# Second attention: the maxima of two neighbouring PSUM banks in one VectorE instruction

**Profiler page.** One profiled execution on the slowest core, in us unless ns is written; L12 is line 12 of the kernel. 1 busy time (PEld: TensorE's weight loads), 2 busy tenths in 40 slices (PEclk: granted clock), 3 DMA queues, 4 the chain that ended last, 5 costly groups with the idle time before them and its releaser, 6 DMA issues. The chain is left out here.

```text
span 1801.4 us, 39931 instructions
## 1 busy us (share of the span) xinstructions
PE 1663.4 (92%) x9512; PEld 726.8 (40%) x9653; DVE 1341.7 (74%) x2803; ACT 1061.4 (59%) x1767; POOL 153.3 (9%) x488
## 2 busy tenths in 40 slices
PE   7999995997777999999999999999999999999976
PEld 3686883445443333333333333333333333332224
DVE  5656556456998899799799889979979988992025
ACT  2221112225663777777777777777777777778961
POOL 0000003002223000000000000000000000000110
PEclk9999997998998999999999999999999999999985
DMA  8531100110000000000000000000000000000000
GB/s 261 191 147 74 73 1 27 32 42 24 23 9 17 0 0 0 1 0 0 0 0 0 0 0 0 0 0 0 0 0 0 0 0 1 0 0 1 0 0 12
DMA packets 31650, 42.22 MB, mean 23 GB/s; under 512 B 4469, under 2 KB 27834, under 8 KB 30714
## 3 DMA queue, kind: packets, MB, share of 16 engines
q1 hardware_dynamic: 31610, 41.69, 6.9%
HBM read 41.16 MB, written 0.52 MB: 23 GB/s over the span
## 5 line engine op out<-in xcount | busy, mean ns | idle before, releaser
L1566 ACT ACTIVATE x_probs<-banks 128x512 f32<-128x512 f32 (+1 forms) x1530 | 847.4, 629 | 283.9 <-PE banks L1457 235.0
L1614 DVE TENSOR_REDUCE x_cmax<-banks 128x401 f32 x1792 | 895.5, 567 | 101.7 <-PE banks L1443 99.9
L1443 PE MATMUL banks<-kT,qa 128*128 (+1 forms) x1792 | 544.2, 335 | 15.9 <-issue 9.5
L1457 PE MATMUL banks<-x_qb,kT 128*128 128x512 bf16 (+1 forms) x1515 | 549.7, 382 | 8.3 <-ACT x_probs L1566 6.3
L1471 PE MATMUL banks<-x_probs,x_vt 128*32 128x512 f32 (+1 forms) x3264 | 436.0, 604 | 1.1 <-ACT x_probs L1566 1.1
L1457 PEld LDWEIGHTS banks<-x_qb,kT 128*128 (+2 forms) x1632 | 154.0, 97 | 468.9 <-issue 314.8
L1443 PEld LDWEIGHTS banks<-kT,qa 128*128 (+1 forms) x1792 | 174.8, 98 | 178.7 <-issue 59.6
L1414 POOL COPY x_vt<-v_nat 128x36 f32 (+1 forms) x408 | 88.1, 217 | 1067.0 <-PE banks L1471 1066.5
L1214 DVE TENSOR_REDUCE cmax<-banks 128x512 f32 (+2 forms) x208 | 129.6, 665 | 13.5 <-PE banks L1058 12.5
L496 ACT ACTIVATE a_pr<-a_ms,a_nmax 128x6404 f32<-128x6404 f32 x8 | 45.1, 5641 | 148.4 <-DVE a_nmax L393 148.4
L326 PE MATMUL banks<-a_pT,a_ctx 128*128 128x128 f32 (+1 forms) x816 | 109.7, 278 | 4.7 <-DVE a_pT L420 4.7
(11 more groups left out here) (234 smaller groups left out, 918.9 us busy)
## 6 DMA issues: line engine op xcount, KB each, us to landing
a_ms<-in_fside_1xSxS_dram SPq DMA_DIRECT2D x6, 3202.0 KB, 10.5
a_ms<-in_fside_1xSxS_dram SPq DMA_DIRECT2D x10, 512.0 KB, 4.5
a_chunk<-in_ctx_dram SPq DMA_DIRECT2D x12, 256.0 KB, 3.8
p_chunk<-in_ctx_dram SPq DMA_DIRECT2D x12, 256.0 KB, 2.8
a_ms<-in_fside_1xSxS_dram SPq DMA_DIRECT2D x1, 1154.0 KB, 5.6
m_w<-in_L_ffn_w_gate_dram SPq DMA_DIRECT2D x16, 64.0 KB, 1.9
m_w<-in_L_ffn_w_up_dram SPq DMA_DIRECT2D x16, 64.0 KB, 2.0
m_w<-in_L_ffn_w_down_dram SPq DMA_DIRECT2D x16, 64.0 KB, 1.9
```

The lines of the kernel that those rows point to most:

```text
L1443: pe.matmul(ps[MAXB + j % MB][:, 0:PN], qa_flat[:, bass.ds(row * P, P)], kT_flat[:, bass.ds((hg * 2 + half) * NK + min(j * PN, NK - PN), PN)],
L1457: pe.matmul(ps[banks[s % len(banks)]][0:rows, :], kT_flat[:, bass.ds((hg * 2 + h // 2) * NK + kt * P, rows)], qb[:, qh, h, :], start=True, ...
L1566: nc.scalar.activation(probs[0:rows, s % PB:s % PB + count, :], big[0:rows, bank:bank + count, :], ACT.Exp).then_inc(probs_ready, count)
L1614: nc.vector.tensor_reduce(cmax[:, bass.ds(row, 1), j:j + 1].rearrange("p r j -> p (r j)"), ps[MAXB + j % MB][:, 0:PN], AX_X, ALU.max).then ...
```

**Timings so far.**

- time, median of 3: 1801.45 us (1799.75 to 1804.95)
- profiled execution's own time (span): 1801.4 us
- TensorE busy: 1663.4 us, 92%
- VectorE busy: 1341.7 us, 74%
- ScalarE busy: 1061.4 us, 59%
- TensorE busy in 900 to 920 us: 19.87 us
- VectorE busy in 900 to 920 us: 18.17 us
- ScalarE busy in 900 to 920 us: 13.96 us
- granted TensorE clock in 900 to 920 us: 1.00

**Task.**

```python
qh = (q @ Wq.T + bq).reshape(B, Nq, H, D).transpose(0, 2, 1, 3)
kh = (k @ Wk.T + bk).reshape(B, Nkv, H, D).transpose(0, 2, 1, 3)
vh = (v @ Wv.T + bv).reshape(B, Nkv, H, D).transpose(0, 2, 1, 3)
attn = jax.nn.softmax(jnp.einsum('bhqd,bhkd->bhqk', qh, kh) * scale, axis=-1)
out = jnp.einsum('bhqk,bhkd->bhqd', attn, vh)
out = out.transpose(0, 2, 1, 3).reshape(B, Nq, C)
return out @ Wo.T + bo
```

**Modification.**

`maxima` loops over pairs of pieces. It waits for both, reduces `[128, 2, 401]` from two neighbouring banks into two columns of `x_cmax`, and then adds 2 to the semaphore that gives banks back. TensorE's code is as it was.

```diff
             def maxima(u):
                 with dve.Fori(0, ROWS) as row:
-                    for j in range(PIECES):
-                        dve.wait_ge(piece_ready, ((u - 1) * ROWS + row) * PIECES + j + 1)
+                    for j in range(0, PIECES, 2):
+                        dve.wait_ge(piece_ready, ((u - 1) * ROWS + row) * PIECES + j + 2)
                         nc.vector.tensor_reduce(
-                            cmax[:, bass.ds(row, 1), j:j + 1].rearrange("p r j -> p (r j)"),
-                            ps[MAXB + j % MB][:, 0:PN], AX_X, ALU.max).then_inc(piece_maxed, 1)
+                            cmax[:, bass.ds(row, 1), j:j + 2].rearrange("p r j -> p (r j)"),
+                            big[:, MAXB + j % MB:MAXB + j % MB + 2, 0:PN], AX_X, ALU.max).then_inc(piece_maxed, 2)
                 dve.wait_ge(piece_maxed, u * ROWS * PIECES + MB)
                 split_maxima(u, cmax)
```

**Outcome.** New time over old: 1.0938, so slower.

The changed kernel takes 1973.62 us (1971.8 to 1976.18, 4 runs); the kernel before took 1803.2 us (1799.75 to 1807.98, 4 runs) beside it. The ratio is 1.0938, 95% interval 1.0913 to 1.0963: slower by 9.4%. The profiled execution's span is 1972.8 us against 1801.4 us, 171.4 us more.

The account below looks back on a forecast made before the run. TensorE was taken to set the pace, delayed by late-returning banks: 1.5 us a row over 112 rows is 170 us, plus 2 us for the units' first pieces. Forecast 1972 us, 1935 to 2005 in 8 of 10; slower: 96%.

Parts of the forecast that it names:

- the way back: From the end of VectorE's maxima to the start of the TensorE piece reusing the bank: 0.155 us, from one place.
- What bounds the part: Where the change acts, TensorE sets the pace with hardly an idle moment; VectorE, about nine tenths busy, follows.
- VectorE's saving: In the maxima, VectorE saves some 0.1 us a pair, which gives nothing back in kernel time.
- The time until a bank comes back: From a pair's second piece to reuse of its first PSUM bank: 0.47 + 0.96 + 0.155, about 1.58 us.
- Where it bites: TensorE waits in three places of a row: first tile 0.24 us, second 0.64, third 0.64; 1.5 us a row.
- How often: The row loss of 1.5 us recurs in 112 rows (1792 pieces): 170 us.
- the first pieces of a unit: At the start of the seven units, waits of the first pieces add 2 us in all.
- The other side: Not slower if a pair's maxima were done and signalled within 0.94 us: near 1785 us; faster by over 0.3%: 2%.
- the wait that goes: In the not-slower case, only piece 11's existing wait in the first tile would go: about 0.15 us a row.

**Why the prediction was right, and where its terms were off.**

The part of the kernel in question works in rows. A row is sixteen matmuls of 401 columns ("pieces"), each into the next of four PSUM banks, whose maxima VectorE then takes; it is spread over three key tiles, each of which ends with the matmuls that weigh the values, about 1 us of them.

The main cause: the change makes PSUM banks come back later to TensorE, which sets the pace. From the start of a pair's second piece to the reuse of its first bank 1.61 us pass (0.48 until VectorE starts, 0.99 for the 802 columns, 0.14 back to TensorE; 1.53 in one place, where the way back took only 0.06), and in three places of a row the order of matmuls leaves less than that, 0.94 us in two of them and 1.15 us in the other. TensorE stands still for 1.60 us a row more than before, and 8.82 us a row became 10.42.

- **What bounds the part.** I took TensorE as the pace and VectorE, nine tenths busy, as a follower. Right. VectorE's maxima shrank from 895.5 to 852.0 us and it brought nothing; cut to a quarter, with the maxima taken of only 40 columns a bank, they brought 21 us, all of it from one wait of 0.19 us a row. I had put VectorE's saving at 0.1 us a pair; it was (895.5 - 852.0) / 896 = 0.05 us, which changes nothing in the sum.
- **The time until a bank comes back** (from the start of a pair's second piece to the reuse of its first bank). Forecast 1.58 us, out of 0.47, 0.96 and 0.155; measured 1.61 us, since the instruction took 0.99 us. I had worked the 0.96 us out from 567 ns for 401 columns and 665 ns for 512, but 665 ns is a mean over several shapes: the instructions of 512 columns alone took 687 ns, and by them 802 columns come to 1.00 us. The causal test: with the maxima taken one bank at a time but still only after both pieces the time was 1.20 us and the kernel took 1883.46 us (one run); with the pair over only 40 columns a bank it fits in the 0.94 us and the kernel took 1784.49 us, below the 1805.38 us of the kernel before.
- **Where it bites.** I named the first tile of a row with 0.24 us, the second and third with 0.64 each. Measured 0.32, 0.68 and 0.60 us. In the first tile the two pieces after the wait start 0.23 us apart, not 0.17 (two merged matmuls of 0.33 us took 0.56). In the third the piece started only 0.06 us after the maxima ended, 0.14 to 0.15 in the others; the last section has what the trace shows of it. The other reuses, with the weighing of about 1 us between, showed no wait.
- **How often.** This step was mis-sized. I counted 112 full rows. But in each of the seven units, sixteen rows each, the last row has no pieces of a next row, so only its first tile waits. The waits then come to 7 x (16 x 0.32 + 15 x (0.68 + 0.60)) = 170.2 us and 7 x 0.32 = 2.2 us for the first pieces of a unit: 172 us, and from the first piece to the last the kernel took 172.3 us longer. I counted about 9 us of waits that don't exist, and took each row 0.08 us too small, 9 us in all. My terms give 1801.45 + 172, about 1973.5 us, of which I made 1972. That this stands so close to the 1973.62 us measured is owed to two errors that cancel; the mechanism was right, the last microseconds were luck.
- **The other side.** I held that the kernel would end near 1785 us if the pair's maxima fitted in 0.94 us. They didn't, but with the pair cut to 40 columns a bank they did, and the kernel took 1784.49 us. Here too the last microseconds are luck: I took 0.15 us a row for the wait that goes, it was 0.19, and the kernel before took 1805.38 us beside it, not 1801.45.

Could it have been something else? Not the clock: the granted clock was 1.00 in the same stretch before and after. Not a slower TensorE: a piece took 335 ns before and 337 after on average. Not a fixed price of reading two banks at once: when TensorE sent the pieces in twos, one pair instruction instead of two single ones cost 71 us (1887.62 against 1816.66) instead of 170, with the same instructions on VectorE.

Two places of the Trainium skill bear on it. The Trainium skill, "Perfetto Trace Analysis", section "Optimizing Scalar/DVE Operations", says that grouping into larger operations can help throughput if the engine is saturated. No run here has VectorE as the pace, so none tests that; the trace shows the other case. VectorE was busy 18.17 of 20 us but did not set the pace, three pair instructions in a row followed each other at (2.83 - 0.99) / 2 = 0.92 us against 2 x 0.485 = 0.97 us for single ones ((2.99 - 0.565) / 5 = 0.485 us each), and that saving reached nobody. The Trainium skill, "VectorE: DVE Perf Modes", section "The TRN2 errata", puts an operation from PSUM at 120 cycles and, without a faster mode, one for each element, at 0.96 GHz, by which I estimate 0.96 us for 802 elements and 0.54 us for 401. Measured were 0.99 and 0.565 us, which decide.

**What to carry to other kernels.**

Before merging two operations that free buffers, compare two times: from the start of the group's last producer to the reuse of its first buffer (hand-over, whole operation, hand-over back), and what the pacing engine has to do in between. Take the second at its shortest place in the order, not on average: a row without waits took 8.63 us for sixteen pieces (with the maxima of only 40 columns a bank), so three pieces on average 1.62 us, which would just have done for 1.61, but the stretches without the 1 us weighing between left 0.94 us. A busy share of 90% on an engine that does not set the pace is no reason to make its work cheaper at the price of latency.

**What the runs showed of the hardware.**

- Maxima from PSUM took 242 ns for 80 columns of two banks, 565 ns for 401 of one and 993 ns for 802 of two: about 1.0 to 1.07 ns a column and some 0.15 us fixed. A straight line through the two times over two banks gives 576 ns for 401 columns, so a jump from reading across two banks, if there is one, is within some 10 ns. That the line held so well to two banks I had only assumed.
- Where VectorE had been waiting, it started 0.47 to 0.48 us after the start of the piece, in all six kernels. The way back, from the end of the maxima to the start of the piece, was 0.14 to 0.15 us in most places, but 0.06 us in the third tile, both under the change and with single maxima after both pieces. I had taken one figure for all. The trace shows one difference between the two: where it was 0.14 us, a register instruction of 0.05 us with the wait comes ahead of the weight load (at 1142.93, weight load at 1143.03, piece at 1143.04); where it was 0.06 us there is none, and the weight load is the first to come (at 1146.07, piece at 1146.07). No run changed this, so it isn't shown to be the cause.
